# Causal attention in groups of 256 queries, and a first expert layer from two fp16 weight parts

## The diff under test

Attention: groups of 256 queries; one PSUM bank holds the scores of two heads, so each exponential and each reduction reads up to 512 columns; the causal mask is added by a matmul with the identity into the same bank; score and maximum matmuls alternate where the list allows it; the last group of an image uses 16 query columns; GpSimd's selections and the masked reductions go. Probabilities lie in four slots of one key tile each. Experts: `w1` and `w3`, scaled by a bound of their size, are split into two fp16 parts, and the tokens likewise; each takes two passes instead of three. Their loading and splitting moves ahead of the end of the attention. The router uses the fp32 pair helper of the other projections. The first steps of the state-space tables on GpSimd wait for the token weights (`f.ws`).

```diff
+        QW = 2 * P
+        NQ = -(-NT // 2)
+        UQ = 2 * NH
+        SLOTS = 4
+        PB = A0[:, 0:2 * SLOTS * NH * QW].bitcast(F32).rearrange("p (s k n) -> p s k n", s=SLOTS, k=NH)
...
-        ahead = paced(0.40, 0.47, 10.0)
-        turned_at = [min(before[m + 1] + 3, UNITS) for m in range(GT)]
...
+        ahead = paced(0.50, 0.60, 12.0)
+        TURN, FIN, KEEP, PVL = 6, 7, 1, 4
...
-            def qk(n):
-                nc.tensor.matmul(PS[:, n % 3, lo:GW], KB[half(y, KR), b * NP + j * P:b * NP + (j + 1) * P],
-                                 QB[half(y, KR), p, (b * NG + g) * GW + lo:(b * NG + g + 1) * GW], start=True, stop=True).then_inc(b_s2, 1)
...
+            def qk(n, p):
...
+                if p == 0 and n >= 3:
                     pe.wait_ge(b_ex, n - 2)
+                edge = j >= 2 * g
+                ins = nc.tensor.matmul(PS[:, n % 3, p * QW + lo:p * QW + hi], KB[half(y, KR), b * NP + j * P:b * NP + (j + 1) * P],
+                                       QB[half(y, KR), p, q0 + lo:q0 + hi], start=True, stop=not edge, skip_group_check=True)
+                if edge:
+                    w = min(hi - lo, P)
+                    ins = nc.tensor.matmul(PS[:, n % 3, p * QW + lo:p * QW + lo + w], ident16[:, :], tri16[:, 1, 0:w],
+                                           start=False, stop=True, skip_group_check=True)
+                if p == 1:
+                    ins.then_inc(b_s2, 1)
...
+            def mx(n, p):
...
+                ins = nc.tensor.matmul(PS[:, 3 + n % 3, p * QW:p * QW + w], QB[half(y, KP), p, at:at + P], KB[half(y, KP), k0:k0 + w],
+                                       start=True, stop=not edge, skip_group_check=True)
...
             next_pv = 0
-            for n in range(UNITS):
-                i = group_of[n]
-                maxima(ahead[n])
...
-                qk(n)
-                if next_pv * NH + (9 if diagonal(next_pv) else 7) == n:
+            for n in range(EU):
+                i = group_of_e[n]
+                maxima(ahead[n] - 1)
...
+                paired = maxima_sent[0] < ahead[n]
+                for p in range(2):
+                    qk(n, p)
+                    if paired:
+                        mx(maxima_sent[0], p)
...
+                if n >= 2 * next_pv + (PVL + 2 if 2 * next_pv in e_before else PVL):
                     pv(next_pv)
                     next_pv += 1
...
-                nc.scalar.activation(PB[:, k, c:GW], PS[:, n % 3, c:GW], ACT.Exp, scale=1.0 / SS).then_inc(b_ex, 1)
+                s_ = PS[:, n % 3, :].rearrange("p (h n) -> p h n", h=2)
+                nc.scalar.activation(PB[:, t % SLOTS, 2 * y:2 * y + 2, lo:hi], s_[:, :, lo:hi], ACT.Exp, scale=1.0 / SS).then_inc(b_ex, 1)
...
-                    nc.gpsimd.affine_select(out=v, in_=v, compare_op=ALU.is_ge, fill=0.0, base=0,
-                                            pattern=[[1, P]], channel_multiplier=-1).then_inc(b_sel, 1)
...
-                if jj < g:
-                    ins = nc.vector.tensor_reduce(MXB[:, m % 2, k, jj:jj + 1], PS[:, 3 + n % 3, 0:GW], AX.X, ALU.max)
-                else:
...
-                    ins = nc.vector.tensor_tensor_reduce(masked[:, k, 0:w], PS[:, 3 + n % 3, 0:w], negw[:, GW - w:GW], 1.0, BIG, ALU.add, ALU.max,
-                                                         MXB[:, m % 2, k, jj:jj + 1])
+                nc.vector.tensor_reduce(MXB[:, m % 2, k:k + 2, kb], s_[:, :, 0:w], AX.X, ALU.max).then_inc(b_s1f, 1)
...
-                for p, w in enumerate((0, 1, 0)):
-                    ins = nc.tensor.matmul(PS[:, ba, 0:GW], m.w1[:, p, k * P:(k + 1) * P], W[:, w, tok],
-                                           start=(p == 0), stop=(p == 2))
+                for p in range(2):
+                    ins = nc.tensor.matmul(PS[:, ba, 0:GW], m.w1[:, p, k * P:(k + 1) * P], W16[:, 0, tok], start=(p == 0), stop=(p == 1))
...
         def f_sp(sp):
-            sp.wait_ge(b_o, GT)
-            for dst, name in ((f.raw1, "f_w1"), (f.raw3, "f_w3"), (f.w2, "f_w2")):
+            sp.wait_ge(b_hs, B * len(HCH))
+            for dst, name in ((f.raw1, "f_w1"), (f.raw3, "f_w3"), (f.w2, "f_w2"), (f.raws, "f_sel")):
                 sp.dma_start(dst, I[name]).then_inc(f.inp, 16)
...
-            split_x(dve, n_ln, Q2, Q2, f.str, None, rms)
-            softmax8(dve, f)
+            for c, tl in enumerate(chunk_tiles):
+                nc.vector.tensor_tensor(Q2[:, tl, :], XN[:, tl, :], b3(stat[:, 3, tl], D), ALU.mult).then_inc(f.str, 1)
+            for c, tl in enumerate(chunk_tiles):
+                dve.wait_ge(f.str, c + 1)
+                s = xs2.rearrange("p t (a n) -> p t a n", n=D)[:, tl, :, :]
+                ch(nc.vector.tensor_scalar(s[:, :, 0, :], Q2[:, tl, :], FX, None, ALU.mult))
+                nc.vector.scalar_tensor_tensor(s[:, :, 1, :], Q2[:, tl, :], FX, s[:, :, 0, :], ALU.mult, ALU.subtract).then_inc(f.xs, 1)
+            softmax8(dve, f, (pr_f, PR_F + PB4))
...
         def f_pe(pe):
-            experts_pe_pre(pe, f, None)
+            ready = lambda c: (f.str, 1 + chunk_of(min(8 * c + 7, TT - 1)))
+            pairs_pe(pe, PR_F, Q2, XTF, f.rw, NE, ready, (f.rsp, 1))
+            pe.wait_ge(pr_k, PR_F + PB4)
+            for c in range(NCH):
+                turn16(pe, c, f.xs, f.xt, f.xw, xs2, 1)
             experts_pe(pe, f)
...
+            pool.wait_ge(f.ws, 1)
+            pool.wait_ge(f.xw, GT + 2)
             for T in (fin0, fin1):
                 ch(nc.gpsimd.memset(T[:, 0, 0:1], 1.0))
...
-            pool.wait_ge(f.xw, GT + 2)
...
-            f_sp(sp)
```

More of the change, by code:

```diff
@@ L412, in tower @@
         pr_f = sem("pairs_product_read")
-        PR_B, PR_O = (k * PB4 for k in range(2))
+        PR_B, PR_O, PR_F = (k * PB4 for k in range(3))
         def pairs_pe(pe, at, src, XT, w, n, ready, weights):
@@ L449, in tower @@
         NH, NKV, HD = 4, 2, 16
+        FHALF = -(-8 * int(8 / 3 * D) // P) * P // 2
+        FX, FW = 2.0 ** 12, 2.0 ** 10
         KP = 3 * HD
@@ L470, in tower @@
         cs = late([P, 2, NT, HH])
[L471 to L480, removed]
+        tri = late([P, 2, P])
+        tri16 = late([P, 2, P], BF16)
+        QW = 2 * P
+        NQ = -(-NT // 2)
+        UQ = 2 * NH
+        MXB = late([P, 2, UQ, NQ])
+        mB = late([P, UQ])
+        mstr = late([P, 2, UQ, 2], F16)
+        MT = late([2 * NH, 2, QW], F16)
+        mw = late([P, 10])
+        mrow = late([4, P])
+        fwm = A4[:, 0:2 * FHALF].rearrange("p (w n) -> p w n", w=2)
+        fsc = sb("f_scales", [P, 4])
+        SLOTS = 4
+        PB = A0[:, 0:2 * SLOTS * NH * QW].bitcast(F32).rearrange("p (s k n) -> p s k n", s=SLOTS, k=NH)
+        obr = sb("obr", [P, 2, NH])
         rmsf = sb("rms_factors", [P, 2, TT])
@@ L504, in tower @@
         b_mc = sem("b_maxima_copied")
[L505 to L512, removed]
+        b_mr = [sem("b_maximum_rows_%d" % k) for k in range(2)]
+        order = [(0, g) for g in range(NQ)] + [(1, g) for g in reversed(range(NQ))]
@@ new lines, in tower @@
+        GB = len(order)
+        q_tiles = lambda g: min(2, NT - 2 * g)
+        q_cols = lambda g: QW if q_tiles(g) == 2 else 16
+        running = lambda counts: [sum(counts[:i]) for i in range(len(counts) + 1)]
+        e_before = running([2 * (2 * g + q_tiles(g)) for _, g in order])
+        m_before = running([2 * (g + 1) * q_tiles(g) for _, g in order])
+        EU, MU = e_before[GB], m_before[GB]
+        group_of_e = [i for i in range(GB) for _ in range(e_before[i + 1] - e_before[i])]
+        group_of_m = [i for i in range(GB) for _ in range(m_before[i + 1] - m_before[i])]
@@ L527, in tower @@
-        maxima_before_fin = [ahead[before[i + 1] + FIN] if i + 1 < GT else UNITS for i in range(GT)]
+            for n in range(EU):
+                g = order[group_of_e[n]][1]
+                t = max(t, max_time * m_before[group_of_e[n] + 1] + lead)
+                at.append(min(int(t / max_time) + 3, MU))
+                t += exp_time * q_cols(g) / QW
+            return at
+        ahead = paced(0.50, 0.60, 12.0)
+        TURN, FIN, KEEP, PVL = 6, 7, 1, 4
+        turned_at = [min(m_before[m + 1] + TURN, MU) for m in range(GB)]
@@ L528, in tower @@
+        exps_before_turn = [sum(a < turned_at[m] for a in ahead) for m in range(GB)]
+        maxima_before_fin = [ahead[e_before[i + 1] + FIN] if e_before[i + 1] + FIN < EU else MU for i in range(GB)]
         half = lambda y, n: slice(y * D, y * D + n)
@@ L540, in b_sp_rows @@
                 sp.wait_ge(b_mc, i + 1)
[L541 to L545, removed]
+                q0 = b * NP + g * QW
+                w = q_tiles(g) * P
+                for y in range(2):
+                    for p in range(2):
+                        k = 2 * y + p
+                        sp.dma_start(QB[y * D + KP:y * D + KR, p, q0:q0 + w], MT[2 * k:2 * k + 2, i % 2, 0:w]).then_inc(b_mr[i % 2], 16)
@@ L547, in b_weights_pe @@
         def b_weights_pe(pe):
             pe.wait_ge(b_w, 1)
```

(192 more changed lines are left out.)

143 lines of the change are left out of this document (62 added, 81 removed).

## What the kernel has to compute

```python
h = _rmsnorm(x, ln1_w)                      # x: 2 x 4097 x 64; NH = 4 heads, NKV = 2, HD = 16
q, k, v = ...                               # h @ wq.T, wk.T, wv.T; rotary on q and k; k, v repeated per pair of heads
scores = jnp.einsum('bhtd,bhsd->bhts', q, k) / jnp.sqrt(jnp.float32(HD))
scores = jnp.where(causal[None, None], scores, jnp.float32(-1e+30))
att = jax.nn.softmax(scores, axis=-1)
y = jnp.einsum('bhts,bhsd->bhtd', att, v).transpose(0, 2, 1, 3).reshape(Bx, Tx, Cx)
x = x + y @ wo.T
flat = _rmsnorm(x, ln2_w).reshape(-1, Cx)
probs = jax.nn.softmax(flat @ router_w.T, axis=-1)
tp, ti = jax.lax.top_k(probs, 2)            # normalised, spread to weights over 8 experts
for e in range(8):                          # hidden size 170
    hh = jax.nn.silu(flat @ w1[e].T) * (flat @ w3[e].T)
    out = out + weights[:, e:e + 1] * (hh @ w2[e].T)
```

## The kernel as it stood

| | |
|---|---|
| median of three runs | 3413.68 us (3410.17 to 3415.89) |
| the profiled execution | 3416.39 us, its span 3414.5 us |
| PE busy | 2616.8 us (77%) |
| DVE busy | 2075.4 us (61%) |
| ACT busy | 1481.5 us (43%) |
| POOL busy | 569.1 us (17%) |

### Profiler output for the unedited kernel

The page is one execution under the profiler, slowest core; times in us unless marked ns, Lnnn a source line. Parts: engine busy times, 40 slices in busy tenths (PEclk is TensorE's granted clock), DMA queues, the critical chain, the costliest instruction groups (busy, mean ns, idle before and its releaser), DMA issues.

```text
span 3414.5 us, 53936 instructions
## 1 busy us (share of the span) xinstructions
PE 2616.8 (77%) x15908; PEld 1071.5 (31%) x15908; DVE 2075.4 (61%) x4295; ACT 1481.5 (43%) x3130; POOL 569.1 (17%) x867
## 2 busy tenths in 40 slices
PE   5379999999999488888888988884599996644160
PEld 1134444444443322222222222233244442322150
DVE  7755555555553777777877777616666667783014
ACT  3235454444445545565566667643233333212020
POOL 5201111111111000000000000038300000221526
PEclk9579999999999767888888889755699997665585
DMA  1100000000000000000000000000000000000213
GB/s 42 50 0 0 0 0 0 0 0 0 0 0 0 38 1 1 1 1 1 1 1 1 1 1 1 1 22 9 1 0 0 0 0 24 0 0 7 44 37 44
DMA packets 49139, 28.52 MB, mean 8 GB/s; under 512 B 43758, under 2 KB 45388, under 8 KB 48620
## 3 DMA queue, kind: packets, MB, share of 16 engines
q1 hardware_dynamic: 43996, 20.39, 2.4%
q0 software_dynamic: 5008, 6.40, 1.1%
HBM read 15.60 MB, written 12.13 MB: 8 GB/s over the span
## 4 chain that ended last, share of the span: by engine, by line
PE 65%; DVE 14%; issue 8%; POOL 6%; ACT 5%; DMA 1%; SPq 1%; DVEq 0%; POOLq 0%; ACTq 0%; PEldq 0%
PE PS L636 10%; PE PS L1910 8%; PE PS L1893 8%; PE PS L621 7%; PE PS L1901 7%; PE PS L609 5%; PE PS L1020 4%; PE PS L1025 3%; DVE A L809 3%; PE PS L1038 3%; ACT A L722 3%; POOL A L2059 2%; POOL XN L1645 2%; POOL expert_rows L1639 2%; PE PS L1795 1%
## 5 line engine op out<-in xcount | busy, mean ns | idle before, releaser
L722 ACT ACTIVATE A<-PS 128x384 f32<-128x384 f32 (+2 forms) x1584 | 630.4, 477 | 377.8 <-PE PS L609 376.4
L809 DVE TENSOR_REDUCE A<-PS 128x1 f32<-128x384 f32 x1320 | 648.4, 549 | 173.4 <-PE PS L621 167.9
L2210 DVE TENSOR_REDUCE A<-PS 128x384 f32 x726 | 393.0, 556 | 364.0 <-PE PS L1901 333.6
L2025 ACT ACTIVATE A<-PS,A 128x384 f32<-128x384 f32 x726 | 410.5, 581 | 353.7 <-PE PS L1893 336.1
L621 PE MATMUL PS<-A 48*128 48x384 f16 (+2 forms) x1584 | 455.7, 373 | 40.3 <-DVE A L809 28.4
L609 PE MATMUL PS<-A 50*128 50x384 f16 (+2 forms) x1584 | 427.4, 359 | 43.7 <-ACT A L722 41.0
L636 PE MATMUL PS<-A 128*17 128x384 f32 (+2 forms) x3168 | 375.4, 552 | 16.3 <-ACT OT L734 16.3
L1901 PE MATMUL PS<-A 128*128 (+1 forms) x1452 | 365.6, 338 | 9.1 <-DVE A L2210 6.5
L1893 PE MATMUL PS<-A 128*128 (+1 forms) x1452 | 364.1, 338 | 3.8 <-ACT A L2025 3.8
L1910 PE MATMUL PS<-A 128*64 128x384 f32 x1452 | 295.5, 503 | 0.0
L2066 POOL TENSOR_TENSOR A<-XN,valid 128x192 f32 (+1 forms) x242 | 122.2, 509 | 883.5 <-PE PS L1910 770.4
(11 more groups left out here) (367 smaller groups left out, 2752.5 us busy)
## 6 DMA issues: line engine op xcount, KB each, us to landing
expert_rows<-zeros POOLq DMA_DIRECT2D x1, 3072.0 KB, 10.6
A<-expert_rows SPq DMA_DIRECT2D x4, 768.0 KB, 9.3
expert_outputs<-A SPq DMA_DIRECT2D x8, 320.0 KB
tokens_scratch<-A SPq DMA_DIRECT2D x1, 2048.0 KB, 6.3
H<-tokens_scratch SPq DMA_DIRECT2D x2, 992.0 KB
A<-in_xpad SPq DMA_DIRECT2D x1, 1584.0 KB, 9.0
A<-A SPq DMA_DIRECT2D x88, 1.5 KB
A<-in_f_w SPq DMA_DIRECT2D x2, 704.0 KB, 5.1
```

Source lines behind the costliest of these rows:

```text
L722: nc.scalar.activation(PB[:, k, c:GW], PS[:, n % 3, c:GW], ACT.Exp, scale=1.0 / SS).then_inc(b_ex, 1)
L809: ins = nc.vector.tensor_reduce(MXB[:, m % 2, k, jj:jj + 1], PS[:, 3 + n % 3, 0:GW], AX.X, ALU.max)
L2025: nc.scalar.activation(PT[:, k, :], PS[:, k % 3, 0:GW], ACT.Exp, scale=msc[:, 3:4]).then_inc(a_ex, 1)
L2210: nc.vector.tensor_reduce(MX[:, u, bass.ds(jj, 1)], PS[:, 3 + u, 0:GW], AX.X, ALU.max).then_inc(a_s1f, 1)
```

## Timing with the edit

New time over old: 1.0017, so close to no change.

| | before | after |
|---|---|---|
| median, 20 runs each | 3414.53 us | 3419.14 us (3414.11 to 3427.90) |
| ratio to before, 95% interval | | 1.0017 (1.0010 to 1.0025) |
| span of the profiled execution | 3414.5 us | 3418.8 us |
| first to last exponential of the causal attention | 1226.9 to 2275.1: 1048 us | 1241.4 to 2387.7: 1146 us |
| last exponential to the end | 1139.5 us | 1031.1 us |

A forecast was written before the change was run, and what follows sets the result against it. It took one long dependent program, with VectorE setting the attention; savings of 145 us there, 90 in the expert loop, 25 in the router and 35 in the choice of experts gave near 3,115, with clock luck 3,105 us (3,025 to 3,190).

The forecast's parts named there:

- its largest term, the attention: Causal attention: wider reductions and exponentials, no masked reductions or GpSimd selections; 850 us instead of about 994, saving about 145.
- filling idle time: Causal attention: fuller banks and scores alternating with maxima fill part of VectorE's idle time, not all; 850 us taken.
- Some luck in the clock: Whole kernel: a favourable clock brings the end from near 3,115 us to 3,105 us.
- The rival: Causal attention: half as many score matmuls again, each a sixth cheaper, make TensorE the limit; 1,237 us, ending at 3,505; chance 0.03.
- Behind the attention: Router, choice of experts and expert loop after the attention: 25, 35 and 90 us saved, 150 us together.
- The choice of experts: After the router: 66 us, slow operations beside a busy GpSimd; its tables now wait, saving 35 us.
- The expert loop: Expert matmuls: a third of 726 on each of two lines goes, 106 us of TensorE; 385 us become about 295, minus 90.
- The router: Between attention and expert loop: 52 us to the first softmax step become 27 us as fp32 pairs, minus 25.

## Review

### Why the prediction was wrong

The forecast was 3,105 us (3,025 to 3,190), faster with a chance of 0.96; the kernel took 3419.1 us against 3414.5 us, 1.0017 of the time. The attention ended 113 us later and what follows it was 108 us shorter. The sum failed in its largest term, the attention. (Its 295 us off 3,413.7 leave 3,119 us, where it says 3,115; that changes nothing.)

**The main cause.** The change adds the causal mask with 528 matmuls by the identity, which take all 128 rows of TensorE's array, between score matmuls that take one half of it. In the trace the two kinds do not start side by side: at the lower clock a mask starts 0.32 us after a 256-column score matmul and the next score 0.22 us after the mask, where masks of 64 rows take 0.21 and 0.11 us. With the masks left out the kernel took 3199.9 us; with all 528 kept, but over the 64 rows of the score's own half (so that half of each triangle is masked), it took 3200.6 us. The attention took 1146 us with the masks, 939 without and 953 with masks on 64 rows. So the use of the full array, not the masks' number or columns, cost some 193 of the 207 us there, and that is what cancelled the gain elsewhere.

**The step that failed.** The prediction took the attention to be set by VectorE and ScalarE (under 740 and 656 us), noted that "neither the masked reductions nor GpSimd's selections remain", and priced nothing in their place. Their sizes were right: VectorE's 1,156 reductions and ScalarE's 1,220 exponentials were busy for 722 and 612 us. But the masking went from GpSimd (74 us, idle otherwise) and from reductions that VectorE had to make anyway to TensorE, which was already busy for 932 of the attention's 1048 us. The attention took 1146 us where 850 were forecast, with TensorE busy for 1127. (The attention before was reckoned at 994 us, from the rate of its middle; the whole of it took 1048.)

**A second loss on TensorE.** The new order issues a maximum matmul beside each score matmul, and the forecast credited that order with filling idle time. In 413 of 875 such pairs both use the same half of the array, where one starts 0.2 us after the other at the lower clock instead of beside it. A key tile (128 keys for all four heads, with one value product and no mask) then took 2.2 us instead of 1.8 on average, and 1.23 instead of 1.16 at the full clock. With the order of heads swapped so that 98 pairs were left in the same half, the kernel took 3334.0 us, 85 us less. With this and masks on 64 rows together it took 3154.2 us, inside the range forecast, though with half of each triangle unmasked.

**The clock.** "Some luck in the clock" was the wrong sign: TensorE was at 1.2 GHz for 678 us of the attention against 430 before. That follows the two losses, as the edits show: 420 us without masks, 409 with masks on 64 rows, 527 with opposite halves alone, 358 with both (each counted from 30 us ahead of the first exponential).

**The rival.** The route to slower was named, TensorE becoming the limit through half as many score matmuls again, but with a chance of 0.03, and for the wrong reason. TensorE did become the limit, but not by the matmuls' number alone: with all of them in place the two edits take off 265 us.

**Behind the attention** 150 us were forecast and 108 came. The choice of experts without GpSimd's tables beside it fell from 69 to 34 us, as forecast (35). Two-input operations of 528 columns that had taken 0.9 to 5.0 us beside a busy GpSimd now take 0.71 us each, as they did in the kernel before once GpSimd was idle (0.71 us from 2417.7 us on). The expert loop went from 427 to 372 us, 54 us less, not 90. Two sizes were off there: the forecast's window of 385 us cut off the loop's ends (TensorE is busy for 409 us in the whole of it) while the 106 us to be saved came from the whole, and two passes cost more than two thirds of three, since the matmuls of `w1` and `w3` took 0.25 us each (121.9/484) for 0.22 before, which leaves 76 us of the 106. TensorE is busy for 341 of the 372 us, VectorE for 275. What fills the rest was not tested. The router gained 10 us for 25: its fp32 pairs end 24 us after its first transpose (27 forecast), but the exponential of the softmax stands on ScalarE behind the copies of the tokens' transposes and starts 16 us later (pairs done at 2448 us, exponential at 2464 to 2466). Another 7 us were gained ahead of the router.

**What stays open.** Even with both edits the attention takes 905 us for VectorE's 716, with 358 us at the lower clock; no run divides that between the turns of 34 groups and the clock. Nor does a run divide the masks' cost between the waits themselves and the longer time at the lower clock that came with them. A stall of 38 us in ScalarE's work beside the narrow last groups was no part of it: with the issue order changed so that the next group's maxima run beside those groups, 13 us of it were left and the time was still 3412.1 us, 0.9997 of before.

### What to carry to other kernels

When work moves to another engine, price it there, by what its neighbours in that queue are doing: a matmul of 128 rows among matmuls of 64 costs the waits on both sides and the overlap of the halves, here several times its own columns. Where two kinds of half-array matmuls alternate, see in the timeline that they start together; a parity in the schedule decides it. An engine that is busy for 89% of a stretch, at a clock that comes and goes, has little room for more work, even if another engine seems to set the pace.

### What the runs showed of the hardware

TensorE can be recorded as busy nearly all the time and still be granted the lower clock. The changed kernel's early groups, where masks are most frequent (window, length, then busy us and instructions of TensorE, its weight loads, VectorE, ScalarE and GpSimd, granted clock, DMA share, GB/s):

```profile
1240.00:1340.00 100.00, 98.50 (x582) 31.64 (x579) 53.48 (x100) 34.05 (x68) 4.52 (x3) 0.50 0.00 1
```

98.5 of 100 us busy, at 0.50 throughout. From 2273 to 2505 us, where the falling groups become small, it stays at 0.50 too. With masks on 64 rows the last eleven groups ran at the full clock but for some 7 us:

```profile
2006.70:2183.30 176.60, 168.82 (x2193) 72.91 (x2192) 127.81 (x250) 143.00 (x285) 0.00 (x0) 0.98 0.01 2
```

At the lower clock a matmul of 256 columns is recorded as busy for 0.39 to 0.42 us, though the next one in the same half starts about 0.2 us after it. The recorded busy time so covers the waits beside the masks as well, and they look like work.
